# Early matmuls without a reader: a swinging bf16 tile in rows of 512 instead of a tile of ones, in a two-layer decoder

**Trace summary.** One profiled execution on the slowest core, in us unless ns is written; L12 is line 12 of the kernel. 1 busy time (PEld: TensorE's weight loads), 2 busy tenths in 40 slices (PEclk: granted clock), 3 DMA queues, 4 the chain that ended last, 5 costly groups with the idle time before them and its releaser, 6 DMA issues.

```text
span 498.6 us, 16397 instructions
## 1 busy us (share of the span) xinstructions
PE 475.3 (95%) x7061; PEld 406.9 (82%) x7067; DVE 365.3 (73%) x820; ACT 321.6 (65%) x591; POOL 4.2 (1%) x15
## 2 busy tenths in 40 slices
PE   7999999999989999999999999899999999896897
PEld 7999999999878888878888888788888788684575
DVE  5576887887658755567966579966969975798973
ACT  4677787877566666677566566666667556445644
POOL 1000000000000000000000000000000000000000
PEclk9999999999999999999999999999999999988999
DMA  6376452200501211111111111111111100000000
GB/s 201 108 254 203 168 166 84 64 23 28 206 1 45 79 50 44 44 44 44 44 44 44 44 44 44 44 44 44 42 44 44 44 3 3 3 1 0 1 11 28
DMA packets 12236, 30.86 MB, mean 62 GB/s; under 512 B 1666, under 2 KB 4867, under 8 KB 11396
## 3 DMA queue, kind: packets, MB, share of 16 engines
q1 hardware_dynamic: 11716, 29.08, 18.2%
q0 software_dynamic: 192, 0.51, 0.3%
q10 hardware_dynamic: 256, 0.23, 0.1%
HBM read 29.35 MB, written 0.46 MB: 60 GB/s over the span
## 4 chain that ended last, share of the span: by engine, by line
PE 69%; DVE 20%; ACT 5%; issue 4%; DMA 1%; DVEq 0%; ACTq 0%
PE psb L1461 10%; PE psb L1451 9%; PE psa L1370 8%; PE psa L1522 8%; PE psb L1540 6%; PE psa L1383 4%; PE pst L1392 4%; PE psb L1423 3%; PE psa L1403 2%; ACT shared L628 2%; DVE shared L998 1%; DVE st L782 1%; PE pst L1607 1%; DVE scratch L972 1%; PE psb L1414 1%
## 5 line engine op out<-in xcount | busy, mean ns | idle before, releaser
L1461 PE MATMUL psb<-wkv,cx 128*125 128x256 f32 x576 | 80.3, 288 | 2.7 <-DVE kx L1004 2.7
L1451 PE MATMUL psb<-cx,wkv 128*128 128x500 f32 x276 | 74.5, 405 | 0.8 <-ACT vmem L471 0.8
L1461 PEld LDWEIGHTS psb<-wkv,cx 128*125 128x125 f32 x576 | 71.0, 186 | 4.9 <-DVE kx L1004 3.0
L471 ACT ACTIVATE vmem<-psb 125x512 f32<-125x512 f32 x45 | 26.8, 596 | 50.1 <-PE psb L1461 49.8
L1451 PEld LDWEIGHTS psb<-cx,wkv 128*128 128x128 f32 x276 | 48.3, 188 | 12.6 <-ACT vmem L471 1.1
L1522 PE MATMUL psa<-qb,kx 32*125 32x112 f32 x1536 | 54.7, 279 | 0.8 <-ACT shared L628 0.6
L998 DVE TENSOR_SCALAR shared<-shared,top 125x896 f32<-125x896 f32 x48 | 30.8, 683 | 32.8 <-ACT shared L628 32.6
L1522 PEld LDWEIGHTS psa<-qb,kx 32*125 32x125 f32 x1536 | 46.3, 183 | 8.3 <-issue 3.5
L628 ACT ACTIVATE shared<-psa 125x1792 f32<-125x1792 f32 x24 | 40.0, 1668 | 17.4 <-PE psa L1522 17.2
L1370 PE MATMUL psa<-cx 128*128 128x448 f32 x192 | 44.5, 382 | 0.7 <-ACT cx L362 0.7
L628 ACT ACTIVATE smem<-psa 125x1792 f32<-125x1792 f32 x23 | 38.3, 1667 | 9.4 <-PE psa L1522 9.4
(11 more groups left out here) (350 smaller groups left out, 833.7 us busy)
## 6 DMA issues: line engine op xcount, KB each, us to landing
ring<-ctx_t_dram SPq DMA_DIRECT2D x24, 500.0 KB, 3.4
whd<-wqk_dram SPq DMA_DIRECT2D x16, 256.0 KB, 2.7
qb<-wvp_dram SPq DMA_DIRECT2D x8, 256.0 KB, 2.8
whd<-wo_dram SPq DMA_DIRECT2D x16, 128.0 KB, 2.6
wraw<-w_dram SPq DMA_DIRECT2D x2, 1024.0 KB, 5.8
mats_sb<-mats_dram SPq DMA_DIRECT2D x1, 1536.0 KB, 8.1
wraw<-gate_dram SPq DMA_DIRECT2D x1, 1024.0 KB, 6.8
wraw<-up_dram SPq DMA_DIRECT2D x1, 1024.0 KB, 6.5
```

The source lines that it names most:

```text
L471: nc.scalar.activation(vu[u % 2][:, 2 * r:2 * r + 2, :, 0:XD], bank[0:CT, :].rearrange("p (t h d) -> p t h d", t=2, d=XD), ACT.Copy).then_ ...
L1451: last = nc.tensor.matmul(bank[:, 0:UT], wkv[a][:, 0, c, m * P:(m + 1) * P], cx[b][u % 2][:, c, :], start=(a == b and c == 0), stop=(a == ...
L1461: last = nc.tensor.matmul(bank[0:CT, t * D:(t + 1) * D], cx[b][u % 2][:, c, a0:a0 + CT], wkv[a][:, 1, c, :], start=(a == b and c == 0), st ...
```

**Timings so far.**

| | before |
|---|---|
| time, median of 3 | 501.18 us (501.16 to 501.75) |
| span of the profiled execution | 498.6 us |
| TensorE matmul busy | 475.3 us (95%) |
| VectorE busy | 365.3 us (73%) |
| ScalarE busy | 321.6 us (65%) |
| mean granted TensorE clock | 0.992 |

**Computes.**

```python
def _L0_attn_ref(x, qkv_w, qkv_b, out_w, out_b):
    b, s, h = x.shape                                   # 8, 56, 256
    qkv = x @ qkv_w + qkv_b
    q, k, v = jnp.split(qkv, 3, axis=-1)                # 16 heads of 128
    q, k, v = (to_heads(q), to_heads(k), to_heads(v))
    scores = jnp.einsum('bhid,bhjd->bhij', q, k) + _alibi_mask(s, 16)[None]
    attn = jax.nn.softmax(scores, axis=-1)
    ctx = jnp.einsum('bhij,bhjd->bhid', attn, v)
    return ctx.transpose(0, 2, 1, 3).reshape(b, s, 2048) @ out_w + out_b

x = x + _L0_attn_ref(_layernorm(x), ...)
x = x + _L0_xattn_ref(_layernorm(x), ctx_2048, ...)     # cross attention, 1500 positions
x = x + _L0_ffn_ref(...)
x = x + _L1_attn_ref(...)
x = x + _L1_xattn_ref(..., ctx_2048, ...)
x = x + _L1_ffn_ref(...)
```

**Change tried.** A tile `swing` of bf16, 128 x 512, is written by one scan on VectorE: each number is -0.99 times the one before, plus 1. It uses space that is written again later. TensorE then multiplies this tile by its own first 128 columns: 5 matmuls once it is written, 3 more once the fourth tile of x has landed, 4 once the moments are there, and 2 after the transposes of xn. The 30 matmuls on ones go away. One more memset on GpSimd moves the counts of its semaphore by one.

```diff
+        swing = wter[:, 0, 0:512]
+        back_and_forth = sb("back_and_forth", [P, 1])
...
         @block.gpsimd
         def _(pool):
+            nc.gpsimd.memset(back_and_forth[:, :], -0.99).then_inc(s_init, 1)
             nc.gpsimd.memset(ones[:, :], 1.0).then_inc(s_init, 1)
...
+            dve.wait_ge(s_init, 2)
+            link(nc.vector.tensor_tensor_scan(swing, back_and_forth[:, 0:1].to_broadcast([P, 512]), ones[:, 0:1].to_broadcast([P, 512]), 0.0,
+                                              ALU.mult, ALU.add))
             normalise0()
...
-            pe.wait_ge(s_init, 1)
-            rounded = ones.bitcast(F32R)
-            for _ in range(6):
-                nc.tensor.matmul(T0[:, 0:P], ones[:, :], ones[:, :], start=True, stop=True)
-            for _ in range(8):
-                nc.tensor.matmul(T0[:, 0:P], rounded[:, :], rounded[:, :], start=True, stop=True)
-            for k in range(16):
-                g = 32 * (k % 4)
-                nc.tensor.matmul(PS[k % 4][:, 0, 0:TT], rounded[g:g + 32, :], rounded[g:g + 32, 0:TT], start=True, stop=True, tile_position=(g, 0))
+            def warm_up(n):
+
+                for _ in range(n):
+                    nc.tensor.matmul(T0, swing[:, 0:P], swing, start=True, stop=True)
+
+            pe.wait_ge(s_dve, 1)
+            warm_up(5)
+            pe.wait_ge(s_x[3], 16)
+            warm_up(3)
+            pe.wait_ge(s_var[0], NT)
+            warm_up(4)
             pe.wait_ge(s_const, 16)
             turn_xn()
+            warm_up(2)
```

More of the change, by code:

```diff
@@ L353, in _ @@
             nc.scalar.preload_act_table_set("natural_log_exp_and_others")
-            act.wait_ge(s_init, 2)
+            act.wait_ge(s_init, 3)
             root(0, n=NT)
@@ L427, in _ @@
                         act.wait_ge(s_wr, 1)
-                        act.wait_ge(s_init, 3)
+                        act.wait_ge(s_init, 4)
                     n = (h - 8) // 2
@@ L570, in floor_h @@
                 if t == 0:
-                    act.wait_ge(s_init, 6)
+                    act.wait_ge(s_init, 7)
                 act.wait_ge(s_z, 2 * t + 2)
```

**Estimate beforehand.** It took the first 15 us as bound by the chain from x's landing to the first head's scores, partly on slow TensorE. Gains of 0.5 and 1.6 us, less 0.4, gave 501.18 - 1.7 = 499.5 us, 8 times in 10 within 498.7 to 501.0.

**Outcome.** The edit saved 0.53% of the run time.

| | before | with the change |
|---|---|---|
| median | 501.17 us (6 runs, 500.05 to 501.75) | 498.37 us (6 runs, 497.81 to 500.03) |
| ratio | | 0.9947, 95% interval 0.9932 to 0.9963 |
| span of the profiled execution | 498.6 us | 497.7 us |
| mean granted TensorE clock of it | 0.992 | 0.997 |

The kernel is faster by 2.66 us by the ratio (0.0053 x 501.17; the interval gives 1.85 to 3.41 us). The two profiled executions are only 0.9 us apart, because the one of after is among the longer of its six: it took 499.52 us as a run, and the other five had a median of 498.34 us.

The account below looks back on a forecast made before the run.

Parts of the forecast that it names:

- the clock, not a wait, makes the first products slow: Head 0's first twelve products take 4.11 us against head 1's 2.48 us because TensorE still runs at 1.2 GHz.
- rows of 512 have it up by 6 us: Dense 512-column rows from about 2 us raise TensorE's clock by 6 us, and it is still up at 7.55.
- The way to the other side: Rows don't raise the clock in time; transposes slip 0.4 us, first products 0.15 us, giving 501.7 us; slower: 0.07.
- The start of the products: Head 0's first products cannot start before the remainder of the weights, at about 9.45 us: 0.5 us sooner.
- The products, forecast to save 1.6 us: Head 0's first twelve products take about 2.5 us instead of 4.11: 1.6 us more saved.
- the sum of 2.1 us: Start-up gain over head 0's products: 0.5 us from their sooner start plus 1.6 us from their shorter time.
- the 0.4 us taken off for loads and hand-overs that don't move: After 14 us TensorE is nearly always busy, so most of the 2.1 us reaches the end, less 0.4 us.
- one execution's start was taken for every execution's: At the start, transposes of 1.74 us and first products of 4.11 us were read from the profile of before.

**Why the time fell, and where the prediction was wrong.**

The main cause is TensorE's clock at the start. In the first profile of before, the first products of head 0 come 0.37 us apart, which for 448 columns is 1.2 GHz, and only the last of the twelve faster; with the change all come about 0.20 us apart, the level of 2.4 GHz. With rows of 512 ahead of them the first twelve products of head 0 took 2.74, 2.78 and 2.75 us in three profiled executions (the change, the same with a constant tile, the same without its last two rows). With the old ones they took 4.02 to 4.85 us in six: five of the kernel before, and one with the scan and the memset added to it. The third head's products began at 20.64 to 20.79 us in the former and, in the kernel before, at 22.36, 22.36, 22.63, 23.20 and 23.66 us: means of 20.72 and 22.84, 2.12 us apart. The measured gain is 2.66 us with an interval from 1.85 to 3.41 us, which holds these 2.12 us. What of the gain is beyond them, if anything, is not settled.

That the rows do it and not their numbers was shown by setting the scan's factor to 0, so that the tile is constant: 497.65 us, ratio 0.9941 (0.9925 to 0.9958), against 0.9947 with swinging numbers. That it is not the scan or the memset was shown by these two alone: ratio 1.0. And without any early matmul the kernel took 500.74 us, ratio 0.9997: the old ones were worth nothing that can be measured. What it is about the rows is not shown. They have 512 columns, they are bf16, and they run until 7.17 to 7.68 us, where the ones end at about 6.6 us; no run let the old forms run on up to the transposes, or wide rows end as early as they did.

Point by point:

- **The forecast that the clock, not a wait, makes the first products slow: right. That rows of 512 have it up by 6 us: too early.** The first was read from the trace of before: products 0.38 us apart, and then at twice the rate. (It put the rise about 2.3 us after the products begin; the row itself has them slow until 12.68 us, 2.7 us after they begin at 10.00.) With the change the rows still started 0.43 us apart at 7.10 us and the transposes behind them were fast; with the constant tile the first transposes were slow too; without the last two rows the rate doubled among the last three rows, from 6.3 us on. In all three it was in time for the products.
- **The way to the other side, slow rows that push the transposes back by 0.4 us and the products with them: half of it came, and it cost nothing here.** The forecast had the last four rows end at 7.9 us (four times 0.43 us from their release at 5.6 us would be 7.3). They ended at 7.68 us, and the transposes began at 7.75 us instead of 7.55, with x 0.18 us later. But the transposes were no longer on the chain: the first products waited for the remainder of the weights. The two rows behind the transposes ended at 9.31 us, and TensorE then stood idle for 0.41 us before the products.
- **The start of the products, forecast 0.5 us sooner: right as to what sets it, too large.** In the two first profiles they began 0.29 us sooner, with x landing 0.18 us later; the remainder of the weights set the start, as forecast. The mean of the five profiles of before and the three with rows of 512 is 0.30 us.
- **The products, forecast to save 1.6 us: right in the mean, by luck.** In the trace that was read they took 4.11 us, and 2.74 with the change: 1.37 us. The 2.5 us set down for them was the share of the chain that the next head's products have, and theirs spread over 2.68 us from the first start to the last end. The mean saving over the five and the three profiles is 1.61 us (4.37 to 2.76), because the old start was dearer in other executions than in that trace. The products for v, at which the forecast had nothing, give another 0.2 us in the mean (1.61 to 1.41). So the sum of 2.1 us met the mean of 2.12 us by errors that cancel.
- **A step that failed: the 0.4 us taken off for loads and hand-overs that don't move.** No row stood behind it, and it is not borne out: the third head's products begin 2.12 us sooner in the mean, and the span ends 2.25 us sooner (499.01 us in the five profiles, 496.75 us in the three). Without it the forecast would have been 501.2 - 2.1 = 499.1 us. In the two first profiles the lead did shrink, from 1.63 us at the third and the sixth head (43.13 to 41.50 us) to 0.87 us behind 434 us; part of it went at a load of the context that ended a wait of ScalarE (from its instructions in order of time, of the change):

```profile
153.74 1.04 ACT L396 ACTIVATE cx<-ring 128x1000 fp32r<-128x1000 f32 x1 [1.74 <-DMA ring<-ctx_t_dram]
```

But that differs between executions: with the constant tile, in the same view, the same load ended the wait 0.62 us sooner, and the span was 495.8 us:

```profile
153.12 1.04 ACT L396 ACTIVATE cx<-ring 128x1000 fp32r<-128x1000 f32 x1 [1.47 <-DMA ring<-ctx_t_dram]
```

- **The other step that failed: one execution's start was taken for every execution's.** The forecast of 499.5 us (498.7 to 501.0) was summed from one trace of before, in which the clock rose in the middle of the first products. By the start of the third head it is one of the two cheapest of five. In one other execution the ones raised the clock, it was lost again, and the products and those for v behind them took 4.85 and 1.89 us; in another it stayed low through the first and into the second, 4.82 and 1.91 us. The mean of the five starts is 0.48 us later than that of the profile (22.84 against 22.36). Read for what that trace alone gave, the start would have been worth 1.63 us, not 2.1. The measured gain of 2.66 us is some 0.5 us more than the 2.12 us seen at the start; the cause of that remainder stays open, and as the interval begins at 1.85 us there may be none.

The Trainium skill's page "TensorE: Matmul & The Clock Gate" says, in its section "What's actually happening", that the point at which the clock rises differs from run to run, because the monitor's cycle does not begin with the kernel. The trace agrees as to the spread: with the same code the first products took 4.02 to 4.85 us. The reason for it no run here shows.

The half-clock stretches between 434 and 458 us, which the kernel before showed twice in its profile and the changed kernel once, were a rival. In these two executions they gave nothing: the lead was 0.87 us ahead of them and 0.86 us behind. And among timed executions with the same mean clock the gain is there all the same: 500.59 us before and 498.14 us with rows of 512 in the mean of those with 0.997.

**What to carry to other kernels.**

Where the first real matmuls of a kernel run at half rate, compare their durations with the same instructions later, and try rows of 512, as here, up to them; here it did not matter whether those rows held swinging numbers or ones, and the two rows put into the next gap were not needed either. Before a start-up cost is summed from one trace, take several profiles of the same code: here the clock rose at another point in other executions, and one profile understated the mean cost by half a microsecond. And take nothing off a sum for lost lead unless a row shows where it is lost.

**What the runs showed of the hardware that was not expected.**

- TensorE was busy with the 30 matmuls on ones from 0.99 to 6.56 us, nearly without a gap, and the transposes behind them still took 1.74 us, the time that they take with no early matmul at all. Of six profiled executions with these ones, one raised the clock before the transposes (1.23 us for them), and it had lost it by the products.
- In one execution, with rows of 512 ahead, the clock outlived idle times of 0.65 and 0.84 us (products 2.75 us). In one with swinging numbers in the narrower forms, it was still up for the transposes after 0.85 us of idle time (1.12 us for them) and low when the products began after another 0.84 us (4.15 us). What decides between the two was not settled.
- A scan on VectorE over 128x512 elements took 1.22 us, where a subtraction over as many fp32 elements took 0.69 us.
